# A second, turned copy of x in the input of a cross-attention and expert kernel

## The diff under test

The host lays x out a second time: each batch is 128 partitions of 960 floats, the 512 of a token's row (112 partitions used), and 4 x 112 of the turned copy. One DMA loads both. TensorE turns only the mean of the tokens, spread over 128 columns, into PSUM; VectorE subtracts it from the turned copy (`centre`), ScalarE rounds three quarters of that to the high part, VectorE makes the low part (`low_x`). The reciprocal deviation moves into the scale and the bias of the softmax's exponential. TensorE's rank matmuls now stand behind the first read-out and wait for `centre`.

```diff
-                sp.dma_start(x_sb[0:S, j.slot(4), :], x_rows[bass.ds(j.times(S), S), :]).then_inc(x_ld[j.slot(4)], 16)
+                sp.dma_start(x_sb[:, j.slot(4), :], x[bass.ds(j.times(1), 1), :, :].rearrange("o p w -> p (o w)")
+                             ).then_inc(x_ld[j.slot(4)], 16)
...
 GpSimd, stats1(j)
-                pool.tensor_tensor(ve1[:, a, 1:2], mv1[:, a, 0:1], minus[0:S, :], ALU.mult).then_inc(ve1_ok, 1)
-                pool.tensor_tensor(ln1[:, a, 0:1], ve1[:, a, 0:1], half[0:S, :], ALU.pow).then_inc(rs1_ok, 1)
+                pool.tensor_tensor(ve1[:, a, 1:2], ve1[:, a, 0:1], dim[0:S, :], ALU.mult).then_inc(ve1_ok, 1)
-                pool.tensor_tensor(ln1[:, a, 1:2], ve1[:, a, 1:2], ln1[:, a, 0:1], ALU.mult).then_inc(nm1_ok, 1)
-                pool.tensor_tensor(std1[:, j.slot(4), :], ve1[:, a, 0:1], ln1[:, a, 0:1], ALU.mult).then_inc(std_ok, 1)
+                pool.tensor_tensor(rs1[:, j.slot(4):j.slot(4) + 1], ve1[:, a, 1:2], half[0:S, :], ALU.pow).then_inc(rs1_ok, 1)
...
 ScalarE
-                act.activation(pr[0:S, :], score_ps[a][0:S, 0:M], ACT.Exp, bias=nbias[:, a:a + 1], scale=SCALE,
+                act.activation(pr[0:S, :], score_ps[a][0:S, 0:M], ACT.Exp, bias=nbias[:, a:a + 1], scale=rs1[:, j.slot(4):j.slot(4) + 1],
...
-            def turned_x(j):
-                act.wait_ge(xnT_mm, j.times(1, 1))
+            def high_x(j):
+                act.wait_ge(xc_ok, j.times(1, 1))
                 if j.at_least(1):
                     act.wait_ge(score_mm, j.times(1))
-                act.activation(xnT_hi[:, :, 0:S], xT_ps[:, 0:KS * S].rearrange("p (k s) -> p k s", k=KS),
-                               ACT.Copy).then_inc(xnT_hi_ok, 1)
-
-            def apply1(j):
...
-                act.activation(xn[:, :], x_sb[0:S, j.slot(4), :], ACT.Identity, bias=ln1[:, a, 1:2],
-                               scale=ln1[:, a, 0:1]).then_inc(xn_ok, 1)
+                act.activation(xnT_hi[:, :, 0:S], xc[:, 0:KS, 0:S], ACT.Copy).then_inc(xnT_hi_ok, 1)
...
 VectorE, exp_bias(j), x_logits(j)
-                dve.tensor_scalar(nbias[:, a:a + 1], nmax[:, a:a + 1], SCALE, None, ALU.mult).then_inc(nbias_ok, 1)
+                dve.wait_ge(rs1_ok, j.times(1, 1))
+                dve.tensor_scalar(nbias[:, a:a + 1], nmax[:, a:a + 1], rs1[:, j.slot(4):j.slot(4) + 1], None, ALU.mult
+                                  ).then_inc(nbias_ok, 1)
-                dve.wait_ge(std_ok, j.times(1, 1))
-                dve.tensor_scalar(lgx[:, j.slot(2), :], score_ps[j.slot(2)][0:S, ME:MG], std1[:, j.slot(4), :], None, ALU.mult
-                                  ).then_inc(lgx_ok, 1)
+                dve.tensor_copy(lgx[:, j.slot(2), :], score_ps[j.slot(2)][0:S, ME:MG]).then_inc(lgx_ok, 1)
...
 VectorE, batch(i)
                 if soon.within(B):
+                    centre(soon)
                     low_part(soon, 0)
                     low_part(soon, 1)
                 if gated.within(B):
                     place(gated)
                 if soon.within(B):
-                    turned_x(soon)
+                    low_x(soon)
                     low_part(soon, 2)
...
-            def turned_x(j):
+            def centre(j):
+                dve.wait_ge(mean_mm, j.times(1, 1))
+                if j.at_least(1):
+                    dve.wait_ge(xnT_ok, j.times(1))
+                    dve.wait_ge(score_mm, j.times(1))
+                dve.tensor_tensor(xc[:, :, 0:S], x_sb[:, j.slot(4), D:XW].rearrange("p (k s) -> p k s", k=KC),
+                                  mean_ps.rearrange("p (k s) -> p k s", k=1).to_broadcast([P, KC, S]), ALU.subtract
+                                  ).then_inc(xc_ok, 1)
+
+            def low_x(j):
                 dve.wait_ge(xnT_hi_ok, j.times(1, 1))
-                dve.tensor_tensor(xnT_lo[:, :, 0:S], xT_ps[:, 0:KS * S].rearrange("p (k s) -> p k s", k=KS),
-                                  xnT_hi[:, :, 0:S].bitcast(F32), ALU.subtract).then_inc(xnT_ok, 1)
-                dve.tensor_copy(xnT_full[:, 0:S], xT_ps[:, KS * S:KC * S]).then_inc(xnT_full_ok, 1)
+                dve.tensor_tensor(xnT_lo[:, :, 0:S], xc[:, 0:KS, 0:S], xnT_hi[:, :, 0:S].bitcast(F32), ALU.subtract
+                                  ).then_inc(xnT_ok, 1)
...
 TensorE
-            def x_turn(j):
-                pe.wait_ge(xn_ok, j.times(1, 1))
-                for k in range(KC):
-                    last = pe.transpose(xT_ps[:, k * S:(k + 1) * S], xn[:, k * P:(k + 1) * P],
-                                        ident[0:S, 0:S])
-                last.then_inc(xnT_mm, 1)
+            def turn_mean(j):
+                pe.wait_ge(mv1_ok, j.times(1, 1))
+                if j.at_least(5):
+                    pe.wait_ge(posm_ok, j.times(1, -4))
+                if j.at_least(1):
+                    pe.wait_ge(xc_ok, j.times(1))
+                else:
+                    pe.wait_ge(wg_ok, 1)
+                pe.transpose(mean_ps, mv1[:, j.slot(2), 0:1].to_broadcast([S, P]), ident[0:S, 0:S]).then_inc(mean_mm, 1)
...
 ranks(j)
+                if j.turn is not None or j.at < B - 4:
+                    pe.wait_ge(xc_ok, j.times(1, 5))
...
 TensorE, batch(i)
                 if scored.within(B):
                     scores(scored)
+                if turned.within(B):
+                    turn_mean(turned)
...
                 if turned.within(B):
                     ctx_turn(turned, 0)
                     ctx_turn(turned, 1)
+                if now.within(B):
+                    read_out(now, 0)
                 if i.plus(-2).within(B):
                     ranks(i.plus(-2))
-                if now.within(B):
-                    read_out(now, 0)
...
                 if turned.within(B):
-                    x_turn(turned)
                     ctx_turn(turned, 2)
```

More of the change, by code:

```diff
@@ L108, in build @@
 def build(nc, x, ctx, mask, small, w_exp, b_exp, out):
-    B, S, D = x.shape
+    B, D = x.shape[0], out.shape[1]
+    S = out.shape[0] // B
     M = ctx.shape[1]
@@ L140, in build @@
     assert TAIL + 2 * TURN == B and 2 * TURN < EARLY < TILES
-    x_rows = x.rearrange("b s d -> (b s) d")
+    XW = D + KC * S
+    assert x.shape[2] == XW and x.shape[1] == P
     mid = nc.dram_tensor("mid_rows", (N + 1, D), F32, kind="Internal").ap()
@@ L162, in build @@
         minus = sb("minus", [P, 1])
+        dim = sb("dim", [P, 1])
         token_ids = sb("token_ids", [P, B], I32)
@@ L187, in build @@
         gv = sb("gv", [P, B])
-        x_sb = sb("x_sb", [P, 4, D])
+        x_sb = sb("x_sb", [P, 4, XW])
         ctx_sb = sb("ctx_sb", [P, 4 * MC, E + D])
         turned = sb("turned", [P, 2, MC * S])
-        xn = sb("xn", [S, D])
         xnT_hi = sb("xnT_hi", [P, KS, SE], F32R)
         xnT_lo = sb("xnT_lo", [P, KS, SE], F32R)
-        xnT_full = sb("xnT_full", [P, SE])
+        xc = sb("xc", [P, KC, SE])
+        xnT_full = xc[:, KS, :]
         ctxT_hi = sb("ctxT_hi", [P, KS, MG], F32R)
@@ L203, in build @@
         ve1 = sb("ve1", [S, 2, 2])
-        ln1 = sb("ln1", [S, 2, 2])
+        rs1 = sb("rs1", [S, 4])
         st2 = sb("st2", [S, 2, 6])
@@ L207, in build @@
         ve2 = sb("ve2", [S, 2, 2])
-        std1 = sb("std1", [S, 4, 1])
         lgx = sb("lgx", [S, 2, E])
@@ L251, in build @@
         put = sb("put", [P, 4], U32)
-        rows, biases, res = x_sb, ctx_sb[:, 0:E, E:], ctx_sb[:, E:E + 4, E:]
+        rows, biases, res = x_sb[:, :, 0:D], ctx_sb[:, 0:E, E:], ctx_sb[:, E:E + 4, E:]
         rn = sb("rn", [P, 2, D])
@@ L264, in build @@
         prob_ps = ps("prob_ps")
-        xT_ps = prob_ps
         small_ps = ps("small_ps")
         rank_ps = small_ps[0:S, P + E:P + 2 * E]
+        mean_ps = small_ps[:, 0:S]
         valid_ps = read_both[:, 0:B]
@@ L302, in build @@
         set_dve, any_ok, valid_mm, th_ok, gv_ok = (sem(n) for n in ("set_dve", "any_ok", "valid_mm", "th_ok", "gv_ok"))
-        st1_ok, mv1_ok, ve1_ok, rs1_ok, nm1_ok, xn_ok = (
-            sem(n) for n in ("st1_ok", "mv1_ok", "ve1_ok", "rs1_ok", "nm1_ok", "xn_ok"))
-        xnT_mm, xnT_ok = sem("xnT_mm"), sem("xnT_ok")
+        st1_ok, mv1_ok, ve1_ok, rs1_ok = (sem(n) for n in ("st1_ok", "mv1_ok", "ve1_ok", "rs1_ok"))
+        mean_mm, xc_ok, xnT_ok = sem("mean_mm"), sem("xc_ok"), sem("xnT_ok")
         ctxT_mm = sem("ctxT_mm")
         ctxT_hi_ok, ctxT_ok = sem("ctxT_hi_ok"), sem("ctxT_ok")
-        xnT_hi_ok, xnT_full_ok, ctxT_full_ok = sem("xnT_hi_ok"), sem("xnT_full_ok"), sem("ctxT_full_ok")
+        xnT_hi_ok, ctxT_full_ok = sem("xnT_hi_ok"), sem("ctxT_full_ok")
         score_mm, max_ok, nbias_ok, pr_ok = sem("score_mm"), sem("max_ok"), sem("nbias_ok"), sem("pr_ok")
@@ L315, in build @@
         wg_part_ok, wg_mm, wg_ok = sem("wg_part_ok"), sem("wg_mm"), sem("wg_ok")
-        std_ok, lgx_ok, lg_ok, gr_ok = sem("std_ok"), sem("lgx_ok"), sem("lg_ok"), sem("gr_ok")
+        lgx_ok, lg_ok, gr_ok = sem("lgx_ok"), sem("lg_ok"), sem("gr_ok")
         lmax_ok, lsh_ok, lsum_ok, key_ok, kmax_ok, hot_ok = (
@@ L327, in build @@
```

(47 more changed lines are left out.)

## What the kernel has to compute

```python
# x (32, 112, 512), ctx (32, 375, 512), Wg (512, 8), W (8, 512, 512), b (8, 512), all float32
def layernorm(x):                     # no scale, no bias
    m, v = mean(x, -1), var(x, -1)
    return (x - m) / sqrt(v + 1e-5)
def xattn(h, ctx, mask):              # per batch
    scores = einsum('bsd,bmd->bsm', h, ctx) / sqrt(512)
    attn = softmax(where(mask[:, None, :], scores, -1e30))
    return where(any(mask), einsum('bsm,bmd->bsd', attn, ctx), 0)
def ffn(h):                           # each token goes to its best expert
    probs = softmax(h @ Wg); e = argmax(probs)
    return (h @ W[e] + b[e]) * probs[e]
x = x + tanh(g_xattn) * xattn(layernorm(x), ctx, mask)
x = x + tanh(g_ffn) * ffn(layernorm(x))
```

## The kernel as it stood

| | |
|---|---|
| median of 3 runs | 383.31 us (383.24 to 389.26) |
| the profiled execution | 385.3 us, its span 383.4 us |
| mean granted TensorE clock | 0.985 |
| HBM read, written | 52.06 MB, 17.10 MB |

### One profiled run, no edit

How to read it: one execution, slowest core, us unless ns; L and a number is a source line. 1 busy time by engine, 2 the same in 40 slices (tenths; PEclk the granted TensorE clock), 3 DMA queues, 4 the chain that set the end, 5 groups by cost and what they waited for, 6 DMA issues and landing times.

```text
span 383.4 us, 9645 instructions
## 1 busy us (share of the span) xinstructions
PE 357.7 (93%) x2052; PEld 301.4 (79%) x2053; DVE 302.3 (79%) x1087; ACT 222.0 (58%) x520; POOL 227.7 (59%) x482
## 2 busy tenths in 40 slices
PE   7899999999999999999999899797899999999980
PEld 7688888888888888878878788675677878878760
DVE  4678889899899899898889999848777677777660
ACT  4567777777777777776766767532434444444410
POOL 5244675665665666666655667746666566667630
PEclk9999999999999999999999999989999999999995
DMA  7948788778788888988866776934545444444510
GB/s 222 269 147 234 174 193 234 199 212 238 178 209 213 203 188 212 221 188 211 218 175 157 201 208 167 241 117 111 149 137 163 158 148 146 132 146 149 154 35 0
DMA packets 31442, 67.65 MB, mean 176 GB/s; under 512 B 10578, under 2 KB 11094, under 8 KB 31416
## 3 DMA queue, kind: packets, MB, share of 16 engines
q1 hardware_dynamic: 24600, 50.74, 52.1%
q0 software_dynamic: 6624, 16.58, 14.1%
q10 hardware_dynamic: 192, 0.03, 0.1%
HBM read 52.06 MB, written 17.10 MB: 180 GB/s over the span
## 4 chain that ended last, share of the span: by engine, by line
PE 67%; DVE 11%; DMA 10%; issue 4%; ACT 2%; SPq 1%; POOL 1%; DVEq 1%; POOLq 0%; ACTq 0%
PE read_both L1205 10%; PE read_both L1206 9%; PE ctx_ps L1142 8%; PE score_ps L1240 6%; PE score_ps L1242 6%; PE score_ps L1241 6%; DMA ctx_sb<-in_ctx 5%; PE score_ps L1171 4%; PE score_ps L1166 3%; PE score_ps L1167 3%; PE score_ps L1168 3%; PE ctx_ps L1226 3%; PE prob_ps L1151 2%; PE prob_ps L1180 2%; DMA x_sb<-mid_rows,take 2%
## 5 line engine op out<-in xcount | busy, mean ns | idle before, releaser
L1205 PE MATMUL read_both<-ctx_sb,turned 125*112 125x264 f32 x192 | 61.8, 404 | 2.5 <-issue 2.1
L1240 PE MATMUL score_ps<-w_hi,ctxT_hi 128*128 x140 | 58.5, 418 | 1.2 <-DVE ctxT_lo L934 1.2
L993 DVE TENSOR_TENSOR ctxT_lo<-ctx_ps,ctxT_hi 128x375 fp32r<-128x375 f32 x95 | 48.8, 541 | 12.0 <-ACT ctxT_hi L642 11.7
L1206 PE MATMUL read_both<-ctx_sb,turned 125*112 125x256 f32 x192 | 58.0, 384 | 0.0
L536 POOL DMA_INDIRECT token_list<-pay,pos x32 | 32.3, 1008 | 41.9 <-DVE pos L913 40.5
L1242 PE MATMUL score_ps<-w_lo,ctxT_hi 128*128 x140 | 55.1, 394 | 0.0
L1241 PE MATMUL score_ps<-w_hi,ctxT_lo 128*128 x140 | 55.0, 393 | 0.0
L1142 PE MATMUL ctx_ps<-ident,ctx_sb 125*128 125x125 f32 x378 | 51.4, 271 | 2.8 <-DMA ctx_sb<-in_ctx 1.5
L603 POOL DMA_INDIRECT x_sb<-mid_rows,take x35 | 34.6, 988 | 29.7 <-DVE ctx_sb L953 15.2
L612 POOL DMA_INDIRECT out_rows<-ctx_sb,put x35 | 40.2, 1150 | 17.2 <-issue 9.4
L651 ACT ACTIVATE rn<-x_sb,li 128x512 f32<-128x512 f32 x35 | 28.5, 815 | 33.2 <-DMA x_sb<-mid_rows,take 33.1
(11 more groups left out here) (147 smaller groups left out, 821.1 us busy)
## 6 DMA issues: line engine op xcount, KB each, us to landing
ctx_sb<-in_ctx SPq DMA_DIRECT2D x32, 682.5 KB
w_raw<-in_L_ffn_W SPq DMA_DIRECT2D x32, 256.0 KB, 4.8
x_sb<-in_x SPq DMA_DIRECT2D x32, 224.0 KB, 4.0
mid_rows<-x SPq DMA_DIRECT2D x32, 224.0 KB, 3.1
ctx_sb<-in_ctx SPq DMA_DIRECT2D x32, 79.2 KB
ctx_sb<-in_L_ffn_b SPq DMA_DIRECT2D x8, 256.0 KB, 5.3
li<-token_list SPq DMA_DIRECT2D x35, 2.0 KB, 1.9
x_sb<-mid_rows,take POOLq DMA_INDIRECT x35, 3.4
```

Source lines behind the costliest of these rows:

```text
L993: dve.tensor_tensor(ctxT_lo[:, k, 0:M], ctx_ps(j, k)[:, 0:M], ctxT_hi[:, k, 0:M].bitcast(F32), ALU.subtract).then_inc(ctxT_ok, 1)
L1205: pe.matmul(read_a, weight, values[:, 0:E + HALF], start=(c == 0), stop=(c == MC - 1))
L1206: last = pe.matmul(read_b, weight, values[:, E + HALF:], start=(c == 0), stop=(c == MC - 1))
L1240: pe.matmul(y_ps[a][:, :], hi, w_hi[:, chunk], start=(k == 0), stop=False)
```

## Measured

Slower: a run takes 6.5% more time than it did.

The changed kernel took 409.47 us (median of 10 runs, 407.07 to 414.82), the kernel before 383.79 us (median of 10): a ratio of 1.0654, 95% interval 1.0618 to 1.069. The ratio is taken from the fast runs alone, without the one slow run of each kernel (389.26 and 414.82 us), so it is not quite the quotient of the two medians. It is slower by 6.5%, where 381 us was forecast. The profiled execution took 407.7 us, its span 405.6 us, 22.2 us more than before.

The account below looks back on a forecast made before the run. The prediction took TensorE to bound the attention stage (busy 59.31 of 60 us). Of at most 0.41 us a batch gained, VectorE, late ctx low parts and DMA left about 0.07, 2 us over 32 batches: 381 us, range 373 to 391.

Parts of the forecast that it names:

- TensorE gains at most 0.41 us a batch: Attention stage: TensorE loses four transposes of x (0.55 us) and gains one of the mean; at most 13 us over 32 batches.
- the forecast 0.14: TensorE's one added transpose of the mean was to take 0.14 us a batch, a quarter of the four removed.
- VectorE can hardly go under 7.0 us: VectorE, 6.45 us a batch, reaches about 6.85 us plus waits, so its period can hardly be under 7.0 us.
- 0.67 forecast: VectorE's new subtraction of the mean over 448 columns was to take 0.67 us a batch.
- the 2 us that were to be left as a gain: Expected net gain: the period falls by about 0.07 us to some 7.1 us, over 32 batches.
- The low parts of ctx come later for TensorE: VectorE's new subtraction precedes ctx's low parts: TensorE's last transposes come up to 0.67 us later, while TensorE arrives 0.41 earlier.
- The load of x costs 1.05 us of DMA a batch, 6.9 us in all: DMA queue: x grows from 224 to 480 KB ahead of ctx, adding 1.05 us for about 6.9 us a batch.
- The way to the other side, 393 us: Ctx lands 1 us later, x's load waits for a residual; TensorE waits half a us a batch, 0.3 us net.

## Review

### Why the prediction was wrong

**The cause of the outcome.** The change grew the load of x from 224 to 480 KB under one semaphore, and VectorE waits for that semaphore inside a ring of one batch: load of x(j+4), its statistics, the residual of batch j+1, the issue of the load of x(j+5). The load landed in 5.7 us instead of 4.2. With 2.5 to 3 us from the statistics to the next issue, three batches in a row took 8.6 us each. The 31 batches between the first and the last residual grew from 228.0 to 249.4 us, or from 7.4 to 8.0 us each. That is 21.4 of the 22.2 us by which the span grew. With the large load put alone into the kernel before, and nothing else changed, the time was 411.13 us; with all of the change but only the 224 KB loaded (after the first four batches the turned copy was not loaded again, and the kernel computed with the old one), 393.65 us; with the turned copy in a load and a semaphore of its own behind ctx, 448 of the 480 KB still moving, 393.70 us. So the bytes did it, and mostly by their place ahead of what others wait for.

The times of the 31 batches, one trace each, show how the 21.4 us are made up. With the turned copy in a load of its own but still ahead of ctx they took 238.7 us, 10.7 less than in the changed kernel: that is what the statistics lost by waiting for bytes that they do not read (with up to 32 KB of unread filling in it, which this comparison can't take out). With the copy behind ctx they took 234.8, 3.9 less: that is ctx landing later for TensorE, whose weight loads waited 7.8 us in 120 us for it and then 1.5. Without the extra bytes they took 229.8, 5.0 less, so the bytes cost something even where they come last; which wait this is stays open. The last 1.8 us to the 228.0 of the kernel before go with the new arithmetic. The whole times (ratios 1.0654, 1.0399, 1.0194, 1.0215) can't be split like this, as the second and the last of these kernels also started 4 to 5 us later.

**TensorE gains at most 0.41 us a batch.** The four transposes of x went and one of the mean came (3.8 us busy for 14, so 0.27 us each and not the forecast 0.14; alone it took twice its share of the four, which ran back to back). So 0.28 us a batch was taken from TensorE, within the bound. But the gain never reached the end: even without the extra bytes the 31 batches took 229.8 us against 228.0.

**VectorE can hardly go under 7.0 us.** Nothing speaks against this. The subtraction of the mean took 0.620 us (0.67 forecast), but the 2 us that were to be left as a gain did not come. Without the extra bytes VectorE was busy 55.87 of 60 us and its residuals stood 7.2 us apart in most batches, no better than before. An attempt to relieve it by giving the low part to GpSimd gave no answer, since a small addition on VectorE then took longer by nearly the same time. That VectorE is what takes the gain of the transposes is read from its busy time, and not shown by a run that frees it.

**The low parts of ctx come later for TensorE.** This was small: in the changed kernel TensorE's weight loads waited 2.5 us in 120 us for them (1.0 us before).

**The load of x costs 1.05 us of DMA a batch, 6.9 us in all.** This is the step that failed. The extra bytes were priced as a share of the DMA engines' time and compared with the period, as if a load had only to fit in; 6.9 is under 7.2, so next to nothing was charged. (The sum is also a little low: 16 batches in 120 us are 7.5 us each, of which 80.7% is 6.05 us, and with the 1.05 us it comes to 7.1.) What counted was the latency of that one load, and its landing time grew by 1.5 us. The latency was on a path that came back once per batch. It could have been seen in the kernel before, whose chain had VectorE's statistics, the residual and the issue of the next load of x in one line:

```profile
161.08 0.70 DVE st L784
...
162.60 0.76 DVE x L848
...
164.06 0.32 SPq L373
```

From the statistics to the issue it is 2.98 us (0.46 of it idle), and with the landing of 4.2 us 7.2, where the kernel ran at 7.4 us a batch. So there was little room for 1.5 us more. In 100 to 220 us the statistics already waited for x in 3 of 16 batches, 0.9 us in all:

```profile
DVE st L784 <- DMA x_sb<-in_x: 0.9, 3, 0.4
```

**The way to the other side, 393 us.** It had the right kind of path, load behind residual, but took ctx as the load that is late and charged 0.3 us a batch. The measured loss was 21.4/31 = 0.69 us a batch. About half of it, 10.7/31 = 0.35 us, was the wait for x, and ctx coming later was 3.9/31 = 0.13 us. The range, 373 to 391 us, rested on the same price and ended too low.

**Not settled.** The kernel without the extra bytes was 2.15% slower than the one before (1.25 to 3.05), but its batches show only 1.8 us of that. Its trace has 5.1 us more ahead of the first residual, while the changed kernel itself started as early as the one before (24.0 and 24.1 us). In that stretch TensorE's weight loads waited 3.1 us for ctx once (0.3 us in the changed kernel; here the turned copy of the first four batches is issued in a load of its own ahead of ctx), and the granted clock was 0.57 from 10 to 20 us. The kernel that issued the copy there for all batches had the same wait of 3.1 us, a clock of 0.66 and a first residual at 28.5 us. But with VectorE's statistics one step later the first residual came as late, at 28.2 us, at a clock of 1.00 from 0 to 20 us, so the low clock is not needed for a late start. What share the wait and the clock each have was not tried. Moving the statistics one step later in VectorE's order, with the large load kept, took 409.60 us: the wait for x went, and a wait of the residual for TensorE's read-out of 1.0 us a batch came instead.

### What to carry to other kernels

Before bytes are added to a load, find who waits for its semaphore and follow that wait round until it issues the next load of the same kind. If it closes within one step, all of the landing time that goes beyond the slack of that ring counts, and a free share of DMA bandwidth doesn't help: here 1.5 us more of landing became 0.69 us a batch. Data with different readers wants loads and semaphores of its own, issued in the order in which they are needed: that brought the ratio from 1.0654 to 1.0194 with 448 of 480 KB still moved. And when an in-order engine is nearly full, moving a wait to another place in its order can make a second ring as long as the first. Last, an experiment can change the start of a kernel as well as its steady state: the time between the first and the last batch tells the two apart.

### What the runs showed of the hardware

- Landing time in this traffic, behind a store of 224 KB and with 762 KB of ctx issued right behind: 4.2 us for 224 KB and 5.7 us for 480 KB (medians of 16 and 14 loads), with single landings from 4.80 to 6.72 us in three successive batches of the changed kernel.
- A VectorE addition of 8 bf16 columns with both inputs in SBUF took 0.605 to 0.724 us in each of 15 batches, against a median of 0.154 us in the kernel before, while a GpSimd subtraction of two SBUF operands (0.90 us) was running, and ended with it (143.88 + 0.90 = 144.78 us for the subtraction, 144.19 + 0.61 = 144.80 us for the addition, in one batch); the multiplication just ahead of it, with one input in PSUM, took its usual 0.15 us beside the same subtraction. The Trainium skill, "SBUF — State Buffer", section "Who interferes with whom", says that a VectorE instruction with two SBUF inputs contends with a GpSimd instruction that reads SBUF, and that one with at most one such input, outside the modes that use both of its ports, does not. The trace agrees with both halves.
- The DMA engines went up to a share of 0.94 at 227 GB/s in 120 to 180 us with the turned copy behind ctx, while that kernel was 4% faster than the changed one with 0.85 and 209 GB/s. A higher DMA share was no sign of a worse kernel here.
